# Pass 1 stores ahead of the small loads; mixer: half of the projection ahead of the gate, the norm's factors in column order

**Profile.** The page is one execution under the profiler, slowest core; times in us unless marked ns, Lnnn a source line. Parts: engine busy times, 40 slices in busy tenths (PEclk is TensorE's granted clock), DMA queues, the critical chain, the costliest instruction groups (busy, mean ns, idle before and its releaser), DMA issues. The chain is left out here.

```text
span 3584.8 us, 69905 instructions
## 1 busy us (share of the span) xinstructions
PE 3219.6 (90%) x17502; PEld 2717.1 (76%) x17502; DVE 2761.9 (77%) x7623; ACT 2133.0 (60%) x4024; POOL 1905.2 (53%) x1795
## 2 busy tenths in 40 slices
PE   8778889898869999999996989989989869999998
PEld 4467777677758888888885777777777757777777
DVE  8867666676558888888865777777777768999997
ACT  0055555555558888888863444445454437777776
POOL 0044444444446566656654555555555547777776
PEclk9889999999989999999998999999999989999999
DMA  1056656665579999999987999999999976777775
GB/s 43 8 162 203 197 197 199 197 206 197 186 250 320 314 321 318 318 314 321 320 251 254 293 292 295 292 292 294 293 296 292 292 229 213 249 247 249 248 249 183
DMA packets 467776, 887.02 MB, mean 247 GB/s; under 512 B 188662, under 2 KB 266423, under 8 KB 467727
## 3 DMA queue, kind: packets, MB, share of 16 engines
q1 hardware_dynamic: 386190, 781.92, 64.5%
q0 software_dynamic: 81536, 104.53, 14.9%
HBM read 470.27 MB, written 415.95 MB: 247 GB/s over the span
## 5 line engine op out<-in xcount | busy, mean ns | idle before, releaser
L1225 POOL DMA_INDIRECT agg_d<-m_comb,m_rowi x196 | 324.7, 1656 | 410.4 <-DMA agg_d<-m_comb,m_rowi 369.5
L837 POOL DMA_INDIRECT h_d<-k_comb,k_rowi x196 | 315.1, 1608 | 297.0 <-DMA h_d<-k_comb,k_rowi 141.6
L1488 POOL TENSOR_TENSOR f_x2b<-f_x,ffnb_row 128x256 f32<-128x256 f32 x392 | 358.6, 943 | 137.7 <-issue 75.3
L1582 PE MATMUL f_pA<-wabsT,f_absx 128*128 128x256 f32 x1568 | 370.2, 379 | 0.0
L731 ACT ACTIVATE g_qs<-g_pPQ,g_dv 128x256 f32<-128x256 f32 x392 | 183.6, 468 | 308.1 <-DMA h_d<-g_h 253.0
L961 PE MATMUL k_pG<-k_xn,k_en 128*128 128x256 f32 x1568 | 354.8, 380 | 1.4 <-ACT k_en L1051 1.4
L583 POOL TENSOR_TENSOR g_roots<-g_ve,minus_half 128x8 f32<-128x8 f32 x98 | 163.9, 1673 | 341.6 <-DVE g_ve L632 341.6
L1582 PEld LDWEIGHTS f_pA<-wabsT,f_absx 128*128 128x128 f32 x1568 | 297.6, 190 | 41.3
L203 PE MATMUL g_pPQ<-wpq_hi,g_xTh 128*128 128x512 f32 x784 | 320.5, 409 | 0.0
L961 PEld LDWEIGHTS k_pG<-k_xn,k_en 128*128 128x128 f32 x1568 | 290.7, 190 | 36.8 <-ACT k_en L1051 1.6
L203 PE MATMUL g_pPQ<-wpq_lo,g_xTh 128*128 128x512 f32 x784 | 312.6, 399 | 0.0
(11 more groups left out here) (251 smaller groups left out, 9572.8 us busy)
## 6 DMA issues: line engine op xcount, KB each, us to landing
h_d<-g_h SPq DMA_DIRECT2D x98, 528.0 KB, 5.6
m_h<-h_d SPq DMA_DIRECT2D x98, 528.0 KB, 4.8
g_xt<-in_x SPq DMA_DIRECT2D x98, 512.0 KB
q_d<-g_qs SPq DMA_DIRECT2D x98, 512.0 KB, 4.4
k_xt<-in_x SPq DMA_DIRECT2D x98, 512.0 KB
xth_d<-k_xTh SPq DMA_DIRECT2D x98, 512.0 KB, 4.5
xtl_d<-k_xTl SPq DMA_DIRECT2D x98, 512.0 KB, 5.4
agg_d<-k_xb SPq DMA_DIRECT2D x98, 512.0 KB, 6.1
```

What stands on the lines that cost most here:

```text
L837: pool.indirect_dma_start(h1_d[:, :], where, comb[a.b][:, c, :], None, compute_op=ALU.add).then_inc(scattered, 16)
L1225: pool.indirect_dma_start(agg2_d[:, :], where, comb[a.b][:, c, :], None, compute_op=ALU.add).then_inc(scattered, 16)
L1488: last = pool.tensor_tensor(x2b[a.b][:, r, :], x2[a.u][:, r, :], ffnb_row[:, :], ALU.add)
L1582: last = te.matmul(halves(pA)[:, r, :], absx[a.b][:, k, r * P:(r + 1) * P], wabsT[:, k, :], start=False, stop=r % 2 == 1 and k == 1)
```

**Starting point.**

| what | before |
|---|---|
| device time, median of 3 (range) | 3587.71 us (3584.85 to 3588.9) |
| profiled execution, own time / span | 3586.5 / 3584.8 us |
| busy over the span: PE, DVE, ACT, POOL | 3219.6 (90%), 2761.9 (77%), 2133.0 (60%), 1905.2 (53%) us |
| pass 1, 400 to 900 us: PE, DVE, ACT, POOL busy; DMA share | 443.81, 343.68, 288.12, 236.64 us; 0.61 at 199 GB/s |
| mixer, 2000 to 2700 us: PE, DVE, ACT, POOL busy; DMA share | 633.31, 536.83, 349.13, 373.35 us; 1.01 at 293 GB/s |
| granted TensorE clock in the two stretches | 0.99 and 1.00 of full speed |
| DMA queue of SyncE (q1) | 386190 packets, 781.92 MB, 64.5% of 16 engines' span |
| DMA queue of GpSimd (q0) | 81536 packets, 104.53 MB, 14.9% |
| issue to landing, median: `h1` store, `r2` store | 5.6 us, 2.5 us |

**Reference program.**

```python
xn = layernorm(x)
# two graph convolutions, each: segment_sum((xw * norm)[src], dst) + b, and 0.9 * out + 0.1 * before
x = x + gnn(xn, edges, W1, b1, W2, b2) + mix(xn)
x = x + ffn(layernorm(x))           # |x| @ |w|.T with the sign of sign(x) @ sign(w).T, + bias

def mix(x):                         # linear attention with a gate
    q, k, v = split(x @ Wqkv)
    out = q @ (softmax(k, axis=nodes).T @ v)        # per head
    xn = (x - mu) * rsqrt(var + 1e-5) * ln_g + ln_b # a second norm, of the normed x
    gate = sigmoid(gelu(xn @ Wg1 + bg1) @ Wg2 + bg2)
    return out * gate @ Wproj + bproj
```

**Patch.** In pass 1 SyncE issues the stores of the norm's factors and of `qs` and `h1` ahead of the small loads (`dv`, `info`). The row of `r2` is written in column order, so that each partition's four numbers go to four places of 4 bytes instead of one of 16. In the mixer `hscale` then lies in the order of `pH`, and `hpre` is computed without a strided view. TensorE does the first half of the projection of the tile before ahead of the gate product and the second half behind it; VectorE joins the first half ahead of `gated` and no longer behind it.

```diff
                         row = r2_d[a.t:a.t + 1, :] if a.fixed() else r2_d[bass.ds(a.t, 1), :]
-                        sp.dma_start(row.rearrange("a (p r) -> (a p) r", r=ROWS), r2[a.u][:, :]).then_inc(st_out[a.u], 16)
+                        with nc.allow_non_contiguous_dma("four numbers of a partition go to the four rows' places"):
+                            sp.dma_start(row.rearrange("a (r p) -> (a p) r", r=ROWS), r2[a.u][:, :]).then_inc(st_out[a.u], 16)
...
                     load_x(a.ahead(4))
-                    load_small(a.ahead(3))
                     store_roots(a.ahead(1))
                     store(a.ahead(-1))
+                    load_small(a.ahead(3))
...
-                    by_row = [w[:, :].rearrange("p (r n) -> p r n", r=ROWS) for w in (hpre, pH)]
-                    v.tensor_tensor(by_row[0], by_row[1], hscale[a.u][:, :].rearrange("p (n r) -> p r n", r=ROWS), ALU.mult).then_inc(hpre_r, 1)
+                    v.tensor_tensor(hpre[:, :], pH[:, :], hscale[a.u][:, :], ALU.mult).then_inc(hpre_r, 1)
...
+                    join(a.ahead(-1), 0)
                     gated(a)
-                    join(a.ahead(-1), 0)
                     rest_of_gated(a)
...
-                def projection(a):
+                def projection(a, half):
                     if not a.live():
                         return
                     pe.wait_ge(ylo_r, a.t + 1)
                     parts = (yTh[a.b], yTl[a.b])
-                    for half in range(2):
-                        after(pe, zb_r, ROWS * (a.t - 1) + 2 * half + 2)
...
+                    after(pe, zb_r, ROWS * (a.t - 1) + 2 * half + 2)
...
                     edge_sums(a)
+                    projection(a.ahead(-1), 0)
                     pe.wait_ge(hid_lo, a.t + 1)
...
                     last.then_inc(gate_p, 1)
-                    projection(a.ahead(-1))
+                    projection(a.ahead(-1), 1)
```

More of the change, by code:

```diff
@@ L1358, in projection @@
                     parts = (yTh[a.b], yTl[a.b])
-                    for half in range(2):
-                        after(pe, zb_r, ROWS * (a.t - 1) + 2 * half + 2)
[L1361 to L1364, removed]
+                    after(pe, zb_r, ROWS * (a.t - 1) + 2 * half + 2)
+                    te.matmul(pZ[:, half, :], ones[:, :], c_parts[:, :, :].rearrange("p a n -> p (a n)"), start=True, stop=False)
+                    for r in (2 * half, 2 * half + 1):
+                        last = product(te, halves(pZ)[:, r, :], rows_of(parts, r), whole(wproj_s), False, r % 2 == 1)
+                    last.then_inc(z_p, 1)
                 def step(a):
@@ L1381, in step @@
                     last.then_inc(gate_p, 1)
-                    projection(a.ahead(-1))
+                    projection(a.ahead(-1), 1)
                 walk(pe, step)
-                projection(At(24, 1))
+                projection(At(24, 1), 0)
+                projection(At(24, 1), 1)
             @block.scalar
```

**After the run.** Change in run time: +16.2%.

The changed kernel takes 4169.28 us (median of four executions, 4145.49 to 4187.27) beside 3586.28 us for the kernel before, run beside it: 1.1624 times the time before, interval 1.1561 to 1.1687. It is slower by 583 us. The span of the profiled run rose from 3584.8 to 4161.0 us.

A forecast was written before the change was run, and what follows sets the result against it. The prediction took TensorE to bound both stages, idling once a tile, with VectorE's chain setting the mixer's period. From 3588 us it took 55 for pass 1 and 15 for the mixer: about 3518 us, range 3450 to 3600.

The forecast's parts named there:

- the price of a small packet: Pass 1, factors' store: 384 more packets per tile at 0.1 us each, 2.4 us more for 16 engines per tile of 8.1.
- The other side as told: Pass 1: 37,632 four-byte writes delay `qs` and `h1`, mixer stays held by DMA: about 3630 us; slower had chance 0.18.
- The order of the stores: Pass 1: stores issued some 4 to 5 us earlier cut TensorE's 89 us idle; a third taken off, 55 us gained.
- `hpre` (VectorE's product with the norm's factors) without the stride: Mixer, VectorE's chain: 1063 ns falls to 684, 0.38 us a tile, 37 us in all, counted as 15 us.
- The split projection: Mixer, TensorE: half the projection merely fills the gap ahead of the gate, since VectorE's chain sets the period; no gain counted.

**Why the prediction was wrong.**

The main cause of the measured outcome is the store of the norm's factors in column order. It writes 512 pieces of 4 bytes per tile side by side, 16 of them into every 64 bytes of memory, and for each additional packet the DMA engines were busy 0.31 us longer (SyncE's queue rose from 64.5% of 3584.8 us to 73.3% of 4161.0 us on 16 engines, 11,800 us for 37,632 packets). The small packets do not show that time themselves: by the trace they took 10 ns each. 11,300 of the 11,800 us lie on the queue's packets of 4096 and 4224 bytes, which in pass 1 carry x, `qs` and `h1`; there the mean 4096-byte packet went from 180 to 551 ns. Put alone into the kernel before, with the unstrided read that goes with it, this store made pass 1 1408.5 us long instead of 776.9; with it alone taken out of the changed kernel, and the strided read put back that goes with it, the whole came to 3494.22 us, faster than before (0.9768, interval 0.9752 to 0.9785). That the number of pieces alone does not do it, but their place, was shown by writing the same 512 pieces 64 or 512 bytes apart: pass 1 then took 707.1 and 696.5 us, against 680.0 without them.

- **The step that failed** is the price of a small packet, and with it the overlap. The prediction gave the 384 additional packets the 0.1 us that a packet of either queue took on the mean, 2.4 us of 16 engines per tile, and set that beside a DMA share of 0.61 as something that fits. That mean is over packets of some 2 KB. The 4-byte packets took a tenth of it themselves, but what they did to the large packets, which its sum put at nothing, made it 0.31 us each, 7.5 us per tile. With the 4.9 us of before (0.61 of 8.0 us) that is 12.4, more than the 8.0 us that a tile had. At the DMA share of 0.88 that pass 1 shows it makes 14.1 us per tile, and 14.3 were measured; as the 0.31 comes out of the same trace, this shows that the account closes and is no second proof. Pass 1 ran at the pace of its transfers. The remaining 0.12 fits SyncE's stream, which sends a tile's transfers in a burst and then stands (10.2 us a tile, 3.3 before) until GpSimd's gathers have landed behind them; no run took this wait away, so what it adds is open.
- **The other side as told** was right in its cause and short in its size. The prediction named four-byte writes ahead of `qs` and `h1` that cost several mean packets each and make the stores land later, and put 3630 us to it, without a working. The `h1` store did land later, 12.6 us against 5.6. But not these two stores alone were late: GpSimd waited 9.6 us a tile, 0.1 before, for its gathers, which the change leaves alone.
- **The order of the stores: right, and larger than forecast.** The prediction let SyncE issue the stores ahead of the small loads, took 89 us of idle TensorE time as the most that could be gained, and took a third off for the small packets (two thirds are 59; it wrote 55). With the order alone pass 1 fell by 97 us, and ScalarE's wait for the `h1` store went from 2.7 us a tile to 0.4. Where the 8 us above 89 come from was not traced. Beside the 4-byte store the order changed pass 1 by 20 us, which is within the 42 us by which the changed kernel's executions differ.
- **`hpre` (VectorE's product with the norm's factors) without the stride: right to about a microsecond, and then discounted wrongly.** 1063 to 683 ns is 0.38 us a tile, 37 us in all; the mixer became 38.3 us shorter, and 38.2 with the column order alone. The prediction cut this to 15 because the DMA share was 1.01 and the scatters waited for each other. Neither was a bound: the rate rose from 293 to 302 GB/s, and the scatters' wait shrank along with the period (246.4 us in 70 tiles against 257.3 in 67). The page "SBUF — State Buffer" of the Trainium skill says, in its section "Door 1: The DMA port swizzle" (note on SBUF cachelines), that an operand keeps full rate only while accesses in a row hit the same line of 16 bytes; the factors before were read with a step of 16 bytes, and 1063 against 683 ns agrees with it.
- **The split projection (half of it ahead of the gate product) fills a gap and no more**, as predicted. With the split but the strided `hpre` the mixer took 997.7 us (998.8 before). VectorE's idle time ahead of the gated product fell there from 117.1 to 64.4 us in 700, and that ahead of its low part rose from 28.3 to 80.8: the join, VectorE's sum with the projection, only moved from one gap to another.

The page "DMA: Bandwidth & Descriptors" of the Trainium skill warns of this pattern: its section "Rules for kernel authors" says that a strided last dimension becomes one descriptor per element, and its "Specifications" that below 512 bytes the engine reads, modifies and writes. The first agrees with the trace, 384 packets more per tile. The second does not set the price by itself: all pieces were of 4 bytes, and the time gained per piece went from 0.018 to 0.35 us with their place. Whether it has a part in what pieces in the same 64 bytes do, no run here shows.

Open: how small writes that took 10 ns each hold up the large packets. Pieces of one partition alone, four in 28 bytes, added 0.066 us each, so it takes no second partition. Four pieces of four different partitions in 64 bytes, which would tell the number of sharers from who they are, were not tried.

**What to carry to other kernels.**

Before a store is laid out in another order, count how many of its pieces fall into the same 64 bytes of memory: 4-byte pieces side by side added 0.31 to 0.35 us of DMA engine time each, the same pieces 64 bytes apart 0.02. Price a new kind of packet by a run that adds it alone: the mean of the queues (0.1 us) was too low here, and the packets' own 0.01 us still lower, since the time fell on the large packets. Then see whether the engine time that it adds fits into the stage's idle DMA time; a layout that saves 38 us where it is read can cost 632 where it is written. A high DMA share by itself was no bound (1.01 in the mixer): look for an engine of the main chain that waits for a DMA before discounting a gain.

**What the runs showed that was not expected.**

- The cost of the small writes is not on the small writes. With 512 of them side by side they took 10 ns each, and the median 4096-byte packet of pass 1 stayed at 159 ns, but its 95th percentile went from 0.28 to 2.96 us.
- Small writes are not dear by their size. 512 pieces of 4 bytes, 64 bytes apart, landed after 4.7 us (median) and added 27 us to pass 1; 256 side by side landed after 9.8 us and added 475 us.
- A DMA share near 1 left room: at 1.01 the mixer moved 293 GB/s, and when its chain was made shorter it moved 302 at a share of 1.00, with no engine of the main chain waiting for a transfer.
